# Flamingo gated block with a 15-expert layer: the first chunk's residual added on TensorE, weight splits and the second chunk's gates moved ahead

## The chip, the cores and the metric

The kernel runs on one core of a Trainium2 chip. The metric is the device time of one execution, in microseconds. Three runs of the kernel before gave 261.23, 261.86 and 266.53 us, median 261.86.

## The reference, cut to what matters

There are 4096 tokens (32 batches of 128 positions) of width 128. All is float32.

```
x = x + tanh(g_xattn) * cross(layernorm(x))          # cross: at position s, a 128x128 matrix ctx[itok[s]]
x = x + tanh(g_ffn)   * ffn(layernorm(x))
ffn(x): shared = relu(x @ sW1 + sb1) @ sW2 + sb2
        probs = softmax(x @ router_W + router_b)      # 15 experts, the top 3 keep their probability as gate
        routed = sum over experts e of gate[e] * (relu(x @ eW1[e] + eb1[e]) @ eW2[e] + eb2[e])
        shared + routed
```

All 15 experts are computed for every token and multiplied with a gate that is mostly zero. The shared branch is a sixteenth expert with gate 1.

## The kernel before, in words

**Tiling.** Eight chunks of 16 positions x 32 batches = 512 tokens, each of 4 tiles of 128 tokens. A chunk passes through: layernorm 1 (`stats1`, `means1`, `rsqrt1`, `norm1`), transpose of the normed tile (`transpose_xn`, `copy_xnT`), the product with the picked matrices (`cross`), the addition to x (`add_cross`), layernorm 2, transpose (`transpose_xn2`), a split into two float32r parts (`hi_x2`, `lo_x2`), the router, the gates (`shift_logits`, `top_three`, `sum_exps`, `gates`), their transpose (`transpose_gates`) and copy (`copy_gates`). Then come 16 steps u, one per expert: `first(c, u)`, three 512-column matmuls of x's two parts with w1's two parts into one of four z banks; the scaling (L1110) by the gate on VectorE; the split of the result into `t_hi` (ScalarE, L845) and `t_lo` (GpSimd L412, or VectorE L1119); and five steps later `second(c, u)`, three matmuls with w2's parts that add up in `y_bank`. Float32 exactness is kept by the splits: each weight, too, is split once in the prologue into `w1_hi`/`w1_lo` and `w2_hi`/`w2_lo`.

**The order of the work** is written out by hand, engine by engine. While chunk c goes through its 16 steps, the preparation of chunks c+1, c+2 and c+3 is woven in; the tables `AB_1`, `A_2`, `AB_2`, `A_3`, `LATE_4`, `LATE` (L40 to L51) give for each piece the step at which every engine takes it up. Every engine works strictly through its own list and waits on semaphores.

**Gates.** The multiplication in L1110 wants a gate as a row repeated on all 128 partitions. For that the transposed gates are copied (L800), written to HBM by SyncE (`write_gates`, L268) and read back broadcast (`spread_gates`, L278) in five groups of experts: 0-1, 2-3, 4-7, 8-10 and 11-14. Chunk 0's first four experts are spread by matmuls instead (`spread_directly`).

**SyncE's queue** also issues the loads of x (`load_x`, four per chunk), the gather of 16 matrices for each chunk (`gather`, L261, SBUF to SBUF, one DMA each) and the stores. In the main loop it does for c = 0: first half of `gather(3)`, `write_gates(1)`, four groups of `spread_gates(1)`, second half of `gather(3)`, the fifth group; from c = 1 on a `store(c - 1)` stands ahead of `write_gates(c + 1)`. x of chunks 4 to 7 is loaded ahead of that loop, once w1's splits are done, as w1 is kept raw in their place.

**The prologue.** The context matrices are transposed on TensorE through z banks and copied by ScalarE and VectorE. For chunk 0 VectorE picks 12 of the 16 matrices (L1173) and ScalarE 4 (L879). Two half-chunks then run `cross_first`, `add_first` (L970), `stats_first`, `rsqrt_first`, `norm_first`, `transpose_first`, `hi_first` and `lo_first`. TensorE is kept running by dummy transposes (`keep_awake`). `first_four` then does the first four experts with the router in the middle.

**w1's second half** (experts 8 to 15) is loaded (L306), rounded by ScalarE (`hi_w1(8, 16)`, after the direct spreads of the gates), and its low parts are made by GpSimd in pieces 4 and 5 at chunk 0's steps 4 and 5 (L398) and by VectorE at step 4 (L1125).

## Time and profile before

| | |
|---|---|
| median of three runs | 261.86 us |
| the profiled execution's own time | 262.71 us |
| its span on the core | 260.9 us |
| TensorE busy, mean granted clock | 240.7 us, 0.97 |
| VectorE, ScalarE, GpSimd busy | 187.6, 136.7, 165.1 us |
| DMA moved | 46.73 MB |

The span is what the profiler saw from the first to the last instruction; the execution's own time lies 1.8 us above it. TensorE is busy for 92% of the span, the other engines for 52 to 72%. A clock of 1.00 is the level of 2.4 GHz, 0.50 that of 1.2 GHz; a stretch's figure is a mean.

### The profile page before, as it was taken

The page shows a single profiled execution, that of the slowest core. Times are in us where ns is not written, and L with a number is a line of the kernel's source. Part 1 is how long each engine was busy: PE and PEld are TensorE (multiplying, and loading weights), DVE is VectorE, ACT ScalarE, POOL GpSimd, SP SyncE. Part 2 cuts the span into 40 slices and gives each one's busy share as a digit, 9 for nine tenths or more (in the row PEclk, how much of TensorE's full clock was granted, in tenths as well). Part 3 has the DMA queues.
Part 4 walks back from the last instruction along what each step waited for, and adds up shares of the span by engine and source line. Part 5 has one row for each costly group of instructions (what it writes and reads, how often), then busy time and mean ns, then how long its engine had stood idle before and what let it go on. Part 6 is the DMA issues. An engine that isn't in the chain of part 4 may idle for free.

```text
span 260.9 us, 4828 instructions
## 1 busy us (share of the span) xinstructions
PE 240.7 (92%) x1358; PEld 191.4 (73%) x1358; DVE 187.6 (72%) x528; ACT 136.7 (52%) x261; POOL 165.1 (63%) x182
## 2 busy tenths in 40 slices
PE   7888949999689979999999998999999999999992
PEld 7666627788468858878867886788778878887881
DVE  2597697854636958997799779985799589745661
ACT  1345865615643467446753875177626753654431
POOL 2136489845825388749674878479536964798730
PEclk9999986999959999999999999999999999999998
DMA  6993496433990169417940695059704920690101
GB/s 191 292 287 93 114 389 190 130 95 115 371 328 6 43 250 368 156 44 270 361 138 21 193 399 200 0 149 334 254 0 115 423 113 20 198 413 20 40 0 42
DMA packets 30540, 46.73 MB, mean 179 GB/s; under 512 B 4377, under 2 KB 23098, under 8 KB 28466
## 3 DMA queue, kind: packets, MB, share of 16 engines
q1 hardware_dynamic: 29936, 46.17, 53.1%
q10 hardware_dynamic: 578, 0.26, 0.4%
q8 instruction: 11, 0.18, 0.3%
q14 instruction: 15, 0.12, 0.1%
HBM read 36.73 MB, written 2.34 MB: 150 GB/s over the span
## 4 chain that ended last, share of the span: by engine, by line
PE 57%; SPq 20%; issue 9%; POOL 5%; DMA 3%; DVE 2%; ACT 1%; DVEq 0%; POOLq 0%; ACTq 0%
SPq L261 9%; PE y_bank L599 9%; PE y_bank L597 9%; PE y_bank L598 9%; PE z L568 8%; PE z L570 8%; PE z L569 8%; SPq L244 5%; POOL t_lo L412 4%; PE att_bank L491 2%; DMA gates_all<-gates_scratch 1%; DMA gates_scratch<-gatesT 1%; PE att_bank L544 1%; SPq L254 1%; PE small_bank L632 1%
## 5 line engine op out<-in xcount | busy, mean ns | idle before, releaser
L412 POOL TENSOR_TENSOR t_lo<-t_all,t_hi 128x512 fp32r<-128x512 f32 x99 | 129.0, 1316 | 58.5 <-ACT t_hi L845 57.9
L845 ACT ACTIVATE t_hi<-t_all 128x512 fp32r<-128x512 f32 x128 | 78.8, 627 | 79.2 <-DVE t_all L1110 77.8
L1110 DVE SCALAR_TENSOR_TENSOR t_all<-z,neg_b1T,gates_all 128x512 f32<-128x512 f32 x120 | 87.6, 743 | 37.8 <-PE z L570 27.7
L568 PE MATMUL z<-x_hi,w_hi 128*128 128x512 f32 x124 | 53.2, 429 | 3.9 <-POOL w_lo L398 3.9
L597 PE MATMUL y_bank<-t_hi,w_hi 128*128 128x512 f32 x128 | 51.8, 405 | 0.2 <-POOL t_lo L412 0.2
L598 PE MATMUL y_bank<-t_hi,w_lo 128*128 128x512 f32 x128 | 51.3, 401 | 0.0
L599 PE MATMUL y_bank<-t_lo,w_hi 128*128 128x512 f32 x128 | 51.3, 401 | 0.0
L570 PE MATMUL z<-x_hi,w_lo 128*128 128x512 f32 x124 | 49.7, 401 | 0.0
L569 PE MATMUL z<-x_lo,w_hi 128*128 128x512 f32 x124 | 49.5, 399 | 0.0
L568 PEld LDWEIGHTS z<-x_hi,w_hi 128*128 128x128 f32 x124 | 23.8, 192 | 10.0 <-POOL w_lo L398 4.3
L1119 DVE TENSOR_TENSOR t_lo<-t_all,t_hi 128x512 fp32r<-128x512 f32 x29 | 24.1, 831 | 8.7 <-ACT t_hi L845 8.7
L597 PEld LDWEIGHTS y_bank<-t_hi,w_hi 128*128 128x128 f32 x128 | 24.7, 193 | 6.2 <-issue 0.8
L599 PEld LDWEIGHTS y_bank<-t_lo,w_hi 128*128 128x128 f32 x128 | 24.6, 193 | 5.9
L598 PEld LDWEIGHTS y_bank<-t_hi,w_lo 128*128 128x128 f32 x128 | 24.7, 193 | 5.6
L570 PEld LDWEIGHTS z<-x_hi,w_lo 128*128 128x128 f32 x124 | 23.7, 191 | 5.6
L569 PEld LDWEIGHTS z<-x_lo,w_hi 128*128 128x128 f32 x124 | 23.9, 193 | 3.8
L754 ACT ACTIVATE xn<-x_sb,shift,rstd 128x128 f32<-128x128 f32 x28 | 12.2, 483 | 6.3 <-POOL shift L393 6.3
L742 ACT ACTIVATE xn<-x_sb,shift,rstd 128x128 f32<-128x128 f32 x28 | 12.1, 483 | 1.6 <-POOL shift L371 1.6
L361 POOL TENSOR_SCALAR var_eps<-mean_var 128x4 f32<-128x4 f32 x8 | 1.8, 227 | 11.9 <-DVE mean_var L948 11.8
L1023 DVE TENSOR_TENSOR x_lo<-flip_bank,x_hi 128x512 fp32r<-128x512 f32 x7 | 4.8, 692 | 6.0 <-ACT x_hi L777 5.9
L491 PE MATMUL att_bank<-ctx_of_pos,xnT 128*32 128x128 f32 x224 | 7.6, 276 | 1.3 <-ACT xnT L764 1.3
L364 POOL TENSOR_TENSOR rstd<-var_eps,minus_half 128x4 f32<-128x4 f32 x8 | 8.3, 1039 | 0.7
(140 smaller groups left out, 277.8 us busy)
## 6 DMA issues: line engine op xcount, KB each, us to landing
gates_all<-gates_scratch SPq DMA_DIRECT2D x16, 1024.0 KB, 7.2
ctx_of_pos<-ctxT SPq DMA_DIRECT2D x112, 64.0 KB, 3.6
gates_all<-gates_scratch SPq DMA_DIRECT2D x14, 512.0 KB, 4.7
gates_all<-gates_scratch SPq DMA_DIRECT2D x8, 768.0 KB, 9.0
gates_all<-in_ctx SPq DMA_DIRECT2D x4, 512.0 KB, 6.8
x_sb<-in_x SPq DMA_DIRECT2D x30, 64.0 KB, 2.0
out_dram<-out_sb SPq DMA_DIRECT2D x28, 64.0 KB, 1.7
x_sb<-in_L_ffn_eW SPq DMA_DIRECT2D x1, 512.0 KB, 5.8
```

Of the source, the lines that this page charges most:

```text
L244: eng.dma_start(tiles_of(c)[32 * q:32 * q + 32, :], rows).then_inc(x_loaded[c], 16)
L261: sp.dma_start(ctx_of_pos[c % 2][:, n, :], ctxT[:, bass.ds(at[n - own[0]], 1), :].rearrange("p a o -> p (a o)"))\
L412: pool.tensor_tensor(t_lo[n][:, :], t[n], t_hi[n][:, :].bitcast(F32), ALU.subtract).then_inc(t_lo_made_pool, 1)
L568: nc.tensor.matmul(zu, w1_hi[:, u, :], x2_hi[p][:, :], start=True, stop=False)
L569: nc.tensor.matmul(zu, w1_hi[:, u, :], x2_lo[p][:, :], start=False, stop=False)
L570: nc.tensor.matmul(zu, w1_lo[:, u, :], x2_hi[p][:, :], start=False, stop=True).then_inc(z_done, 1)
L597: nc.tensor.matmul(y_bank[:, :], w2_hi[:, u, :], t_hi[n][:, :], start=c == 0 and u == 0, stop=False)
L598: nc.tensor.matmul(y_bank[:, :], w2_lo[:, u, :], t_hi[n][:, :], start=False, stop=False)
L599: mm = nc.tensor.matmul(y_bank[:, :], w2_hi[:, u, :], t_lo[n][:, :], start=False, stop=ends)
L845: nc.scalar.activation(t_hi[n][:, :], t[n], ACT.Copy).then_inc(t_hi_made, 1)
L1110: nc.vector.scalar_tensor_tensor(t[n], z[u % Z_BANKS][:, :], neg_b1T[:, u:u + 1], gates_all[:, u - 1, :], ALU.max, ALU.mult).then_inc(t_re ...
L1119: nc.vector.tensor_tensor(t_lo[n][:, :], t[n], t_hi[n][:, :].bitcast(F32), ALU.subtract).then_inc(t_lo_made_dve, 1)
```

## The change: what it does

1. **Chunk 0's residual.** `scales` (the tanh) is made earlier. The picked matrices of chunk 0 are multiplied by it as they are picked. TensorE puts x into the two banks (`x_first`, two float32 matmuls with the identity) and `cross_first` adds onto them. VectorE's `add_first` is gone; statistics are read from the bank, and ScalarE copies the sum to `x_sb` (`copy_x1`). `norm_first(1)` stands ahead of `stats1(1)`.
2. **Weights.** w1's second half is loaded ahead of w2's first; ScalarE rounds it ahead of `norm1(1, 0)`; GpSimd makes its pieces 4 and 5 right after chunk 0's gates, ahead of w2's. `hi_w2(0, 8)` is cut in two. `first_four` becomes `first_two`.
3. **Chunk 1's gates** are transposed at step 12 (was 14) into `flip_bank` and copied at step 12 (was 13).
4. **SyncE.** All 16 gathers of chunk 3 stand behind chunk 1's gate write and first four spreads; x of chunks 5 to 7 is loaded at the end of c = 0.
5. **Steps.** Chunk 3's `add`, `stats2`, `rsqrt2`, `norm2` one step earlier; chunk 4's `stats1` from step 12 to 4; `LATE` from step 1 to 3; `y_add(1)` from 9 to 10.

```diff
-                sums=11, gates=11, transpose3=14, copy3=13)
+                sums=11, gates=11, transpose3=12, copy3=12)
...
-    A_3 = dict(stats1=0, means1=1, rsqrt1=2, norm1=3, transpose1=6, copy1=5, cross=7, add=9, stats2=10, rsqrt2=12,
-               norm2=13)
-    LATE_4 = dict(stats1=12, means1=13, rsqrt1=13)
-    LATE = dict(stats1=1, means1=2, rsqrt1=2)
+    A_3 = dict(stats1=0, means1=1, rsqrt1=2, norm1=3, transpose1=6, copy1=5, cross=7, add=8, stats2=9, rsqrt2=11,
+               norm2=12)
+    LATE_4 = dict(stats1=4, means1=5, rsqrt1=5)
+    LATE = dict(stats1=3, means1=4, rsqrt1=4)
...
-        return 9 if c == 1 else 7
+        return 10 if c == 1 else 7
...
+            sp.dma_start(w1_raw[:, 8:NE, :], eW1[7:E].rearrange("e d h -> d e h")).then_inc(w1_loaded[1], 16)
             sp.dma_start(w2_raw[:, 0, :], sW2).then_inc(w2_loaded[0], 16)
             sp.dma_start(w2_raw[:, 1:8, :], eW2[0:7].rearrange("e h d -> h e d")).then_inc(w2_loaded[0], 16)
-            sp.dma_start(w1_raw[:, 8:NE, :], eW1[7:E].rearrange("e d h -> d e h")).then_inc(w1_loaded[1], 16)
...
-            for c in range(X_EARLY, NCHUNK):
-                load_x(sp, c)
+            load_x(sp, X_EARLY)
             for c in range(NCHUNK):
-                if c + 3 < NCHUNK:
+                if 0 < c and c + 3 < NCHUNK:
                     gather(c + 3, range(0, POS // 2))
...
                 if c + 3 < NCHUNK:
-                    gather(c + 3, range(POS // 2, POS))
+                    gather(c + 3, range(POS // 2 if c > 0 else 0, POS))
                 if c + 1 < NCHUNK:
                     spread_gates(c + 1, range(len(GROUP) - 1, len(GROUP)))
+                if c == 0:
+                    for later in range(X_EARLY + 1, NCHUNK):
+                        load_x(sp, later)
...
-                pool.wait_ge(w2_hi_made, 1)
+                pool.wait_ge(w2_hi_made, 2)
...
             pool.wait_ge(gates_done, 1)
+            for n in range(4, len(W1_LO_POOL)):
+                lo_w1(n)
             for n in range(len(W2_LO_POOL)):
                 lo_w2(n)
...
+            def x_first():
+
+                pe.wait_ge(x_loaded[0], 16 * Q)
+                for half in range(2):
+                    nc.tensor.matmul(first_att[half][:, half * HALF:half * HALF + HALF], ident[:, :],
+                                     tiles_of(0, 2 * half, 2), start=True, stop=False)
+
...
-                                              start=True, stop=True)
+                                              start=False, stop=i == 2 * half + 1)
...
-            keep_awake(6, y_bank)
+            x_first()
             cross_first(0)
             cross_first(1)
-            keep_awake(20, z[3])
+            keep_awake(13, z[3])
...
-            first_four()
+            first_two()
+            first(0, 2)
+            first(0, 3)
...
+            def copy_x1(half):
+                act.wait_ge(first_cross, half + 1)
+                act.wait_ge(first_stats, half + 1)
+                own = slice(half * HALF, half * HALF + HALF)
+                nc.scalar.activation(tiles_of(0, 2 * half, 2), first_att[half][:, own], ACT.Copy).then_inc(first_added, 1)
+
...
             hi_w1(0, 4)
+            copy_x1(0)
+            copy_x1(1)
             hi_w1(4, 8)
             hi_first(0)
             hi_first(1)
+            hi_w1(8, 16)
             norm1(1, 0)
...
-            hi_w2(0, 8)
+            hi_w2(0, 4)
             copy_gates(0)
             copy_spread(1)
-            hi_w1(8, 16)
+            hi_w2(4, 8)
...
-            def add_first(half):
-                dve.wait_ge(first_cross, half + 1)
-                dve.wait_ge(scales_ready, 1)
-                own = slice(half * HALF, half * HALF + HALF)
-                nc.vector.scalar_tensor_tensor(tiles_of(0, 2 * half, 2), first_att[half][:, own], scales[:, 0:1],
-                                               tiles_of(0, 2 * half, 2), ALU.mult, ALU.add).then_inc(first_added, 1)
...
-                    last = nc.vector.tensor_copy(ctx_of_pos[0][:, n, :],
-                                                 ctxT[:, bass.ds(at[n], 1), :].rearrange("p a o -> p (a o)"))
+                    last = nc.vector.tensor_scalar(ctx_of_pos[0][:, n, :],
+                                                   ctxT[:, bass.ds(at[n], 1), :].rearrange("p a o -> p (a o)"),
+                                                   scales[:, 0:1], None, ALU.mult)
                 last.then_inc(picked_dve, 1)
-            add_first(0)
             stats_first(0)
-            add_first(1)
             stats_first(1)
             norm_first(0)
+            norm_first(1)
             stats1(1)
-            norm_first(1)
```

## Rows read from the trace of the kernel before

**Rows 1.** Busy time by stretch: us, busy of each engine (instructions), clock, DMA share, GB/s.
```profile
40.00:50.00 10.00, 9.94 (x46) 7.87 (x45) 7.42 (x22) 5.69 (x14) 9.60 (x11) 0.79 0.56 148
...
70.00:80.00 10.00, 8.51 (x34) 6.86 (x35) 4.27 (x13) 5.08 (x12) 3.58 (x3) 0.66 0.82 285
...
90.00:100.00 10.00, 8.19 (x38) 6.46 (x37) 6.46 (x22) 7.14 (x16) 8.74 (x13) 1.00 0.72 260
```

**Rows 2.** Timeline of TensorE: start us, length us, line, out<-in, [idle before <-releaser].
```profile
11.79 1.09 PE L447 MATMUL z<-ident,gates_all 128*128 128x128 f32 x8 [0.83 <-DMA gates_all<-in_ctx]
...
14.44 0.79 PE L473 MATMUL att_bank<-ctx_of_pos,xnT 128*32 128x128 f32 x16 [0.46 <-ACT ctx_of_pos L879]
...
21.86 0.18 PE L530 MATMUL small_bank<-router_parts,x_hi 128*128 128x32 f32 x1
...
39.44 0.79 PE L568 MATMUL z<-x_hi,w_hi 128*128 128x512 f32 x1 [3.91 <-POOL w_lo L398]
...
46.51 0.25 PE L530 MATMUL small_bank<-router_parts,x_hi 128*128 128x32 f32 x1
```

**Rows 3.** Timeline of TensorE, chunks 1 to 3.
```profile
69.22 0.50 PE L623 MATMUL y_bank<-gatesT_parts,off_rows 80*128 80x512 f32 x1 [1.47 <-DVE off_rows L1146]
...
72.88 0.79 PE L623 MATMUL y_bank<-gatesT_parts,off_rows 80*128 80x512 f32 x1 [1.17 <-ACT y_sb L817]
...
78.98 0.47 PE L568 MATMUL z<-x_hi,w_hi 128*128 128x512 f32 x1
...
97.06 0.63 PE L509 MATMUL flip_bank<-ident,xn 128*128 128x128 f32 x4 [1.81 <-ACT xn L754]
...
131.83 1.08 PE L491 MATMUL att_bank<-ctx_of_pos,xnT 128*32 128x128 f32 x32 [0.64 <-ACT xnT L764]
```

**Rows 4.** Timeline of VectorE in the prologue.
```profile
10.30 1.11 DVE L954 TENSOR_SCALAR xn<-x_sb,mean_var,rstd 128x128 f32<-128x128 f32 x4
...
13.84 1.72 DVE L1173 COPY ctx_of_pos<-ctxT 128x128 f32 x12 [0.23 <-DVE ctxT L963]
...
15.47 0.48 DVE L970 SCALAR_TENSOR_TENSOR x_sb<-att_bank,scales,x_sb 128x256 f32<-128x256 f32 x1
...
18.42 0.87 DVE L941 BATCH_NORM_STATS2 bn<-x_sb 128x6 f32<-128x128 f32 x4
```

**Rows 5.** The page's costliest groups: busy us, mean ns of one, idle before.
```profile
L1110 DVE SCALAR_TENSOR_TENSOR t_all<-z,neg_b1T,gates_all 128x512 f32<-128x512 f32 x120 | 87.6, 743 | 37.8 <-PE z L570 27.7
...
L1023 DVE TENSOR_TENSOR x_lo<-flip_bank,x_hi 128x512 fp32r<-128x512 f32 x7 | 4.8, 692 | 6.0 <-ACT x_hi L777 5.9
```

**Rows 6.** Timeline of GpSimd around the splits of the weights.
```profile
38.20 1.18 POOL L398 TENSOR_TENSOR w_lo<-x_sb,w_hi 128x256 fp32r<-128x256 f32 x1
```

**Rows 7.** Timeline of VectorE, chunk 0, steps 8 and 11.
```profile
41.12 0.75 DVE L1110 SCALAR_TENSOR_TENSOR t_all<-z,neg_b1T,gates_all 128x512 f32<-128x512 f32 x1
...
52.90 0.22 DVE L1083 TENSOR_TENSOR gates_tok<-gates_tok 128x60 fp32r<-128x60 f32 x1
```

**Rows 8.** Timeline of ScalarE: chunk 1's second norm, and its gates copied.
```profile
42.45 0.86 ACT L754 ACTIVATE xn<-x_sb,shift,rstd 128x128 f32<-128x128 f32 x2
...
59.30 0.59 ACT L800 ACTIVATE gatesT<-att_bank 16x512 f32<-16x512 f32 x1 [2.23 <-PE att_bank L544]
```

**Rows 9.** Timeline of SyncE's DMA queue: start us, issuing us, what is issued.
```profile
60.64 0.63 SPq L268 DMA_DIRECT2D gates_scratch<-gatesT  x1
...
62.78 1.78 SPq L278 DMA_DIRECT2D gates_all<-gates_scratch  x4
...
65.45 5.12 SPq L261 DMA_DIRECT2D ctx_of_pos<-ctxT  x8
...
87.60 2.78 SPq L286 DMA_DIRECT2D out_dram<-out_sb  x4
```

**Rows 10.** Timeline of VectorE: chunk 1's first product with its gates.
```profile
66.70 0.75 DVE L1110 SCALAR_TENSOR_TENSOR t_all<-z,neg_b1T,gates_all 128x512 f32<-128x512 f32 x1 [4.01 <-DMA gates_all<-gates_scratch]
```

**Rows 11.** The page's DMA issues: count, KB each, median us to landing.
```profile
ctx_of_pos<-ctxT SPq DMA_DIRECT2D x112, 64.0 KB, 3.6
```

More of the change, by code:

```diff
@@ L427, in _ @@
                 for u in range(NE):
-                    if c == 0 and u in (4, 5):
-                        lo_w1(u)
                     for f, at_step in plan(c):
@@ L506, in transpose_xn2 @@
                     pe.wait_ge(xnT_copied, c + 1)
+                if c == 2:
+                    pe.wait_ge(gatesT_parts_copied, 2)
                 pe.wait_ge(ln2_done, 2 * c)
@@ L538, in transpose_gates @@
                 pe.wait_ge(gates_done, c + 1)
-                bank = att_bank if c > 0 else small_bank
-                if 0 < c < LAST:
+                bank = gates_bank(c)
+                if c == 1:
+                    pe.wait_ge(xnT_copied, 3)
+                elif 0 < c < LAST:
                     pe.wait_ge(x1_ready, c + 1)
@@ L570, in first, with first_two @@
                 nc.tensor.matmul(zu, w1_lo[:, u, :], x2_hi[p][:, :], start=False, stop=True).then_inc(z_done, 1)
-            def first_four():
+            def first_two():
                 pe.wait_ge(first_hi, 2)
                 pe.wait_ge(w1_hi_made, 1)
-                pe.wait_ge(biases_copied, 2)
-                for u in range(Z_BANKS):
+                for u in range(2):
                     nc.tensor.matmul(z[u][:, :], w1_hi[:, u, :], x2_hi[0][:, :], start=True, stop=False)
                 router(0)
-                for u in range(Z_BANKS):
-                    if u % 2 == 0:
-                        pe.wait_ge(w1_lo_pool, u // 2 + 1)
+                for u in range(2):
+                    pe.wait_ge(w1_lo_pool, 1)
                     nc.tensor.matmul(z[u][:, :], w1_hi[:, u, :], x2_lo[0][:, :], start=False, stop=False)
@@ L879, in _ @@
                 nc.scalar.activation(ctx_of_pos[0][:, n, :],
-                                     ctxT[:, bass.ds(at[i], 1), :].rearrange("p a o -> p (a o)"), ACT.Copy)\
-                  .then_inc(picked_act, 1)
-            act.wait_ge(scales_loaded, 32)
-            nc.scalar.activation(scales[:, :], scales_in[:, :], ACT.Tanh).then_inc(scales_ready, 1)
+                                     ctxT[:, bass.ds(at[i], 1), :].rearrange("p a o -> p (a o)"), ACT.Identity,
+                                     scale=scales[:, 0:1]).then_inc(picked_act, 1)
             hi_w1(0, 4)
+            copy_x1(0)
+            copy_x1(1)
             hi_w1(4, 8)
@@ L964, in copy_ctx @@
                   .then_inc(ctx_copied_dve, 1)
-            def add_first(half):
-                dve.wait_ge(first_cross, half + 1)
-                dve.wait_ge(scales_ready, 1)
-                own = slice(half * HALF, half * HALF + HALF)
-                nc.vector.scalar_tensor_tensor(tiles_of(0, 2 * half, 2), first_att[half][:, own], scales[:, 0:1],
-                                               tiles_of(0, 2 * half, 2), ALU.mult, ALU.add).then_inc(first_added, 1)
             def stats_first(half):
                 two = (2 * half, 2 * half + 1)
-                dve.wait_ge(first_added, half + 1)
+                dve.wait_ge(first_cross, half + 1)
                 for i in two:
-                    last = nc.vector.bn_stats(bn2[:, i, :], x_sb[:, i, :])
+                    last = nc.vector.bn_stats(bn2[:, i, :], first_att[half][:, i * D:(i + 1) * D])
                 last.then_inc(first_stats, 1)
@@ L986, in norm_first @@
                 dve.wait_ge(first_rstd, half + 1)
+                dve.wait_ge(first_added, half + 1)
                 for i in two:
```

10 lines of the change are left out of this document (8 added, 2 removed).

## The prediction

> **What bounds the kernel now.** I read the busy time by stretch first: TensorE has work nearly all the time, so what can be won is where it stands still or runs at the lower clock. Two of the stretches of ten microseconds have a granted clock of 0.79 and 0.66; in the one from 90 us TensorE idles almost 2 us and keeps 1.00 [rows 1]. The timeline of TensorE then names each pause. **Pause A**, 3.91 us in chunk 0: `first(0, 8)` waits for w1's low part from GpSimd [rows 2]. **Pause B**, in chunk 1's step 4: 1.47 us for the offset rows from VectorE, then, before the clock is back, 1.17 us for ScalarE's copy of y [rows 3]. Its root stands in VectorE's timeline: the first product with chunk 1's gates waits 4.01 us for their DMA [rows 10], and everything of chunk 1 queues behind it. **Pause C**, 1.81 us at the head of chunk 2, for ScalarE's second norm of chunk 3; **pause D**, 0.64 us in chunk 3, for ScalarE's `xnT` [rows 3], and a like one a chunk later. The rest is TensorE without a gap. I give all places in the time of the run before.
>
> **Prologue.** The two adds go (0.48 us the first [rows 4], the second about the same). In exchange each of 12 picks becomes a multiplication by a value per partition. A copy took 1.72/12, by start distance 0.136 us; the nearest rows of `TENSOR_SCALAR` of that shape took 0.257 us from start to start, with two such values [rows 4]. Those are my bounds: 0 to 1.45 us more over 12. One per-partition value costs about 0.05 us: 743 ns with it against 692 ns for the plain two-operand form of 512 columns [rows 5]. Copy plus one value is 0.19 to 0.20 us, so I take +0.7 us, near the middle. The Trainium skill ("VectorE: DVE Perf Modes", section on the perf-mode tier table) puts float32 `tensor_scalar` in the same double-rate tier as `tensor_copy`. Its rule alone would make the picks cost what the copies cost; the rows show 1.11 us for four against 1.72 us for twelve, so it doesn't settle the price.
>
> Picks end at 16.2 instead of 15.5 us. From there the first half lacks one add (-0.48), the second two, but the two `rstd` of GpSimd follow each other, so `norm_first(1)` ends 0.1 us later than before. `stats1(1)`, 0.87 us with a start distance of 0.8 [rows 4], used to lie in the wait for `rstd` and now stands between `norm_first(1)` and `lo_first`. `first_two` has two matmuls fewer ahead of the router (0.5 us), so the router, which began at 21.86 [rows 2] behind those, starts when `lo_first(1)` is done, at 22.3: **+0.5 us** (bounds -0.25 by the cheap pick, +1.2 by the dear one). Nothing is charged for `x_first`: 512 float32 columns, and 16 products of a quarter of the array each took 0.79 us, as much as 512 columns would; TensorE waited there for picks anyway, 0.46 us [rows 2], and six dummy transposes go. Uncovered it would cost 0.8 us. Nor for the earlier tanh: it holds back ScalarE's copies of the context until the scale has landed, while TensorE waited 0.83 us for the last context load [rows 2]; uncovered, at most some 1 us. Nor for `copy_x1` and `hi_w1(8, 16)`, which lie in ScalarE's waits for `norm_first` and for the shift of chunk 1; uncovered, 1.05 us for the latter.
>
> **Pause A.** GpSimd loses two splits of 1.18 us from steps 4 and 5; its two w2 pieces start some 2.5 us later, behind ScalarE's second half of `hi_w2`, which costs `t_lo` of expert 1 about 1 us and eats part of the gain. `first(0, 8)` can go at once, but `second(0, 3)` behind it needs a `t_lo` that GpSimd ended at 38.20, just ahead of that split [rows 6]: 1.24 us earlier than 39.44 is all that comes there. What is late next is in VectorE's queue, full until `scale(0, 8)` at 41.12 [rows 7] with splits of w2 that don't move; behind it hang `t_hi`, the second half of `norm2(1)` (42.45 to 43.31 [rows 8]), `transpose_xn2(1)`, one `first`, one `second` and the router of chunk 1. With +0.6 from the prologue (the gates' copies sit behind `copy_xnT(1)`), transposes start at 43.9, and 0.45 + 0.7 + 0.7 later the router at 45.8 instead of 46.51 [rows 2]: **-0.7 us** net of the prologue. Bounds: +1.0, if the clock falls in what is left of the pause as it did before [rows 1], and -2.5, if the queue of VectorE runs freer.
>
> **Pause B.** Chunk 1's gates were done at 53.12 [rows 7], yet their copy began at 59.30 [rows 8], the write at 60.64 (when the queue's eight gathers were out) and the spread at 62.78 [rows 9]. Now transposing stands behind `second(0, 7)`, at about 53.0 with the -0.7, so TensorE hardly waits; the copy follows `t_hi` of expert 12, ends at about 54.3, the write goes at once, the spread 2.1 us later at 56.5, landing by 60.4 with the 3.9 us that lay between its issue and VectorE's start before [rows 9, 10]. VectorE wants it at 62.7 - 0.7 = 62.0: no wait, and 1.6 us in hand. Then in chunk 1's step 4 `offsets_of(0)` runs right after `second(0, 15)`, at 67.0. From it to `offsets_of(1)` there lie 3.66 us [rows 3], of which 0.6 was another wait: 70.1, set by ScalarE's `hi_x2`, `norm1` and `copy_y`. So 1.6 us of idle time stay, alone, and pause C shows that such a one leaves the clock up [rows 1, 3]. From there to `first(1, 7)` (6.1 us before, to 78.98 [rows 3]): a clock of 0.66 over 10 us is 3.4 us lost, less 0.6 on idle time. 1.6 of idle plus 2.8 of clock is **-4.4 us**. Bounds: -2.0 (the clock still falls), -6.
>
> **Gathers.** All 16 of chunk 3 now follow the spreads: 56.5 + 1.8 for four spreads [rows 9] + 0.9 to read the indices + 16 x 0.64 (5.12 for eight [rows 9]) = 69.4, landing at 73.0 with the median of 3.6 us from issue to landing [rows 11]. `cross(3)` comes at 78.98 - 5.1 + 1.4 = 75.3. 2.3 us in hand; cost 0. The fifth spread goes at 69.5 and is wanted after 80; the x loads behind it at nobody's cost.
>
> **Pauses C and D.** One step is 1.4 us, and chunk 4's statistics leave step 12: the norm that TensorE waited for comes 1.4 us or more earlier, **-1.8** (bounds -1.0, -1.8). `LATE` at step 3 takes 0.9 us of VectorE from in front of `scale(3, 3)`: -1.0 for both D pauses (bounds 0, -1.3). **Store of chunk 0**: it stood at 87.60 ahead of chunk 2's gate write, issuing for 2.78 us [rows 9]. `y_add` a step later puts both back by 1.8 us; the first group then lands at about the time VectorE wants it: **+0.3** (bounds 0, +1.5).
>
> **Sum**: -0.7 - 4.4 - 1.8 - 1.0 + 0.3 = -7.6 us. The profiled execution took 262.71 us, so 255.1; it lay 0.85 above the median of the runs, so I predict **254.3 us**.
>
> **Rivals.**
> *A stays.* The clock falls in the shortened pause A, the prologue costs its upper bound, D gives nothing: +1.7 and +1.0 on top: 257.0. For it: before, the clock was down from 39 to 44 us. Against: the pause comes in two parts with work between. The Trainium skill ("TensorE: Matmul & The Clock Gate", section on the clock gate) says that the throttled state is the default and that activity releases it; this trace shows the lower clock around A and B and none at C [rows 1]. Chance 0.2.
> *Cheap picks.* If a pick with one value runs like a copy, the skill's rule, the prologue gains 0.25 instead of losing 0.5, and with freer queues A gives 2 more: 251.8. Chance 0.13.
> *Slower: the gathers.* If an issue takes 1.1 us instead of 0.64 while the 2.75 MB of spreads fill the queue, the last lands 7.4 us later, at 80.4. It bites from a landing of 75.3 on; `cross(3)` then waits 5.1 us in the middle of chunk 1 and the clock falls again (2.8): 254.3 + 7.9 = 262.2, no gain at all. Against: eight gathers directly behind four spreads took 0.64 us each [rows 9]. Chance 0.05.
> *The change doesn't move the gates.* If chunk 1's gates still reach HBM at 60 us, since VectorE's or ScalarE's list holds them, B stays: 258.7. Chance 0.05.
> The forecast itself has 0.57, with 252.3 to 256.3 as its own range.
>
> **How the numbers follow.** Two in a hundred, 5.2 us, is what a measurement tells here: faster means under 256.6, slower over 267.1. The forecast and cheap picks lie under it, *A stays* just above: faster 0.79, same 0.18, slower 0.03. Range 250.8 to 257.8.
>
> **What would show it.** Right: no wait for a gates DMA before chunk 1's first product, its write at about 54 us, a granted clock of 1.00 from 62 to 80 us, no pause above 0.5 us before chunk 2's `transpose_xn2(3)`, the router of chunk 1 within 1 us of 45.8. Wrong: a pick of 0.25 us or more from start to start, a pause at `cross(3)` for a gather, a clock under 0.9 around 40 us, or VectorE waiting for chunk 2's gates behind the store.

## The result, and the profile after

The changed kernel takes 259.95 us (median of 20 runs, 256.4 to 265.6) against 263.16 us for the kernel before in 20 runs beside it: the medians lie 3.2 us apart, where I forecast 7.6 us. Every ratio in this document is formed only of those runs of each kernel that lie within 1.5% of its fastest, while the medians are of all runs; here the ratio is 0.985, 95% interval 0.9816 to 0.9884, from 12 runs with a median of 258.4 us and 17 with one of 262.6 us. That is clear of the noise, and less than the 2% that the prediction had set for "faster". The forecast of 254.3 us and the upper end of its range, 257.8 us, are both missed. The profiled execution took 257.55 us with a span of 255.8 us, at a mean clock of 0.981. The forecast put this execution at 255.1 us and the median 0.85 us below it. The execution came out 2.45 us above that, and the median 2.4 us above the execution. These are two misses with different causes. A part of the second lies in the kernel before: the 0.85 us came from three runs, whose median of 261.86 us was 1.3 us under that of the 20 runs beside the change, and against those 20 the profiled execution of before, 262.71 us, lay 0.45 us below the median and not above it.

Where the first one lies is seen by the start of each chunk's router in TensorE's timeline. The forecast's column is the start before, moved by the prediction's terms up to there. "Undisturbed" is a second profiled run of the same kernel, at a mean clock of 0.993 (`e13_change_again`); the name holds for the stretch from 20 us, as behind the rest of pause A its clock falls too (0.57 from 40 to 44 us).

| start of, us | before | forecast | after | undisturbed |
|---|---|---|---|---|
| router, chunk 0 | 21.86 | 22.3 | 22.52 | 23.05 |
| router, chunk 1 | 46.51 | 45.8 | 47.31 | 46.28 |
| router, chunk 2 | 77.31 | 72.2 | 74.01 | 72.92 |
| router, chunk 3 | 101.72 | 95.1 | 95.96 | 94.87 |
| router, chunk 4 | 128.34 | 121.7 | 124.75 | 123.96 |
| router, chunk 7 | 209.72 | 202.1 | 204.60 | 203.84 |
| end of span | 260.9 | 253.3 | 255.8 | 255.0 |

The profiled execution differs from the forecast by +0.2 us at the first row, then from row to row by +1.3 us (chunk 0 to 1), +0.3, -1.0, +2.2 (chunk 3 to 4), and -0.5 for the rest: 2.5 us. Busy time by stretch of the changed kernel (columns as in [rows 1]):

```profile
20.00:30.00 10.00, 8.41 (x40) 6.24 (x38) 6.16 (x41) 5.70 (x12) 6.28 (x10) 0.83 0.35 100
30.00:40.00 10.00, 7.94 (x57) 5.28 (x57) 7.95 (x22) 7.34 (x13) 6.65 (x9) 1.00 0.67 244
40.00:50.00 10.00, 8.50 (x38) 6.22 (x38) 7.72 (x20) 5.94 (x12) 9.60 (x10) 0.83 0.61 185
...
70.00:80.00 10.00, 8.56 (x73) 6.90 (x73) 7.43 (x33) 5.53 (x13) 8.57 (x10) 1.00 0.73 234
...
90.00:100.00 10.00, 8.82 (x47) 7.12 (x45) 7.19 (x21) 7.69 (x15) 6.67 (x6) 1.00 1.03 356
```

The 0.66 that the stretch from 70 us had before is gone: 1.00. The fall around pause A has stayed, 0.83 in the stretch from 40 us (0.79 before [rows 1]). A fall has appeared where there was none, 0.83 in the stretch from 20 us, and TensorE idles again in the stretch from 90 us, although pause C is gone. TensorE's timeline of the changed kernel names both:

```profile
22.52 0.28 PE L544 MATMUL small_bank<-router_parts,x_hi 128*128 128x32 f32 x1 [0.74 <-DVE x_lo L1015]
...
24.13 0.67 PE L597 MATMUL z<-x_lo,w_hi 128*128 128x512 f32 x1 [0.54 <-POOL w_lo L403]
24.60 0.63 PE L598 MATMUL z<-x_hi,w_lo 128*128 128x512 f32 x1
...
40.89 0.47 PE L611 MATMUL y_bank<-t_hi,w_hi 128*128 128x512 f32 x1 [2.17 <-POOL t_lo L417]
...
45.22 0.63 PE L523 MATMUL flip_bank<-ident,xn 128*128 128x128 f32 x4 [0.56 <-ACT xn L770]
...
71.56 0.50 PE L637 MATMUL y_bank<-gatesT_parts,off_rows 80*128 80x512 f32 x1 [1.44 <-ACT y_sb L839]
...
100.89 1.08 PE L503 MATMUL att_bank<-ctx_of_pos,xnT 128*32 128x128 f32 x32 [2.07 <-issue]
```

The last row is the largest new wait: `cross(4)` stands still for 2.07 us. The profile names no releaser ("issue"), but what it multiplies are chunk 4's gathers, and SyncE's queue shows when these went out:

```profile
56.17 0.36 SPq L271 DMA_DIRECT2D gates_scratch<-gatesT  x1
57.70 2.30 SPq L281 DMA_DIRECT2D gates_all<-gates_scratch  x4
61.34 10.48 SPq L264 DMA_DIRECT2D ctx_of_pos<-ctxT  x16
...
85.62 1.74 SPq L289 DMA_DIRECT2D out_dram<-out_sb  x4
87.41 0.46 SPq L271 DMA_DIRECT2D gates_scratch<-gatesT  x1
89.05 1.77 SPq L281 DMA_DIRECT2D gates_all<-gates_scratch  x4
91.71 5.11 SPq L264 DMA_DIRECT2D ctx_of_pos<-ctxT  x8
```

Chunk 1's gates are written at 56.17 and spread at 57.70 (before: 60.64 and 62.78 [rows 9]), and chunk 3's sixteen gathers behind them are met by no wait. The last eight of chunk 4 go out from 91.71 to 96.82 and `cross(4)` starts 4.07 us after that. The row of the last of them alone, and its time from issue to landing:

```profile
L264 SPq DMA_DIRECT2D ctx_of_pos<-ctxT x1: 552/552/552, 96.3 to 96.3; - x1
DMA to landing us min/median/max: 4.5/4.5/4.5
```

It lands at 100.8 us and `cross(4)` starts at 100.89: that is what it waited for. Of the kernel before, three rows of SyncE's queue and one of TensorE's timeline on which the prediction did not draw:

```profile
90.43 0.46 SPq L268 DMA_DIRECT2D gates_scratch<-gatesT  x1
92.07 1.77 SPq L278 DMA_DIRECT2D gates_all<-gates_scratch  x4
94.73 5.20 SPq L261 DMA_DIRECT2D ctx_of_pos<-ctxT  x8
```

```profile
104.50 1.08 PE L491 MATMUL att_bank<-ctx_of_pos,xnT 128*32 128x128 f32 x32
```

From the start of the write of chunk 2's gates to `cross(4)` there lay 14.07 us before, without a wait. After the change it is 13.48 us with a wait of 2.07: TensorE would have been there 11.41 us behind the write. The queue needs 13.5, so no more than 0.6 us had been in hand; by the landing of the last gather of the kernel before (issued at 99.4, landed 4.9 us later) it was 0.2 us. Now 2.66 us less lies between the write and the place where TensorE wants the gathers. Pause C lay there and is gone (1.81 us), and the write, which stands behind the store in both kernels, starts 3.48 us behind the transposing of the gates (83.93) instead of 2.74 (87.69 to 90.43).

### The profile page after: what moved, and what is told of

Its sections match the earlier page's. It is cut to its first block, busy times and chain, and to the rows that moved or that the text cites. A ratio compares the mean times of both kernels' runs of the same rounds, so it can differ in the third digit from the quotient of the medians.

```text
span 255.8 us, 4813 instructions
## 1 busy us (share of the span) xinstructions
PE 238.1 (93%) x1349; PEld 189.7 (74%) x1349; DVE 185.1 (72%) x526; ACT 138.8 (54%) x264; POOL 165.7 (65%) x182
## 4 chain that ended last, share of the span: by engine, by line
PE 79%; DVE 6%; POOL 4%; DMA 3%; issue 3%; ACT 2%; SPq 1%; DVEq 0%; POOLq 0%; ACTq 0%
PE z L584 11%; PE y_bank L611 11%; PE y_bank L612 11%; PE y_bank L613 11%; PE z L586 11%; PE z L585 11%; DMA gates_all<-in_ctx 3%; PE att_bank L503 3%; PE flip_bank L467 1%; PE att_bank L560 1%; DVE t_all L1130 1%; PE small_bank L665 1%; PE small_bank L646 1%; POOL t_lo L417 1%; PE small_bank L546 1%
## 5 line engine op out<-in xcount | busy, mean ns | idle before, releaser
L611 PE MATMUL y_bank<-t_hi,w_hi 128*128 128x512 f32 x128 | 51.2, 400 | 2.4 <-POOL t_lo L417 2.2
L612 PE MATMUL y_bank<-t_hi,w_lo 128*128 128x512 f32 x128 | 50.9, 398 | 0.0
L586 PE MATMUL z<-x_hi,w_lo 128*128 128x512 f32 x126 | 50.3, 399 | 0.0
L585 PE MATMUL z<-x_lo,w_hi 128*128 128x512 f32 x126 | 50.1, 397 | 0.0
L1139 DVE TENSOR_TENSOR t_lo<-t_all,t_hi 128x512 fp32r<-128x512 f32 x29 | 24.8, 856 | 9.1 <-ACT t_hi L867 9.1
L503 PEld LDWEIGHTS att_bank<-ctx_of_pos,xnT 128*32 128x32 f32 x224 | 5.7, 109 | 4.4 <-issue 3.3
```

The lines of the kernel that those rows point to most:

```text
L503: mm = nc.tensor.matmul(att_bank[32 * q:32 * q + 32, i * D:(i + 1) * D], xnT[:, i, 32 * q:32 * q + 32], ctx_of_pos[c % 2][:, TILES * q + i ...
L585: nc.tensor.matmul(zu, w1_hi[:, u, :], x2_lo[p][:, :], start=False, stop=False)
L586: nc.tensor.matmul(zu, w1_lo[:, u, :], x2_hi[p][:, :], start=False, stop=True).then_inc(z_done, 1)
L611: nc.tensor.matmul(y_bank[:, :], w2_hi[:, u, :], t_hi[n][:, :], start=c == 0 and u == 0, stop=False)
L612: nc.tensor.matmul(y_bank[:, :], w2_lo[:, u, :], t_hi[n][:, :], start=False, stop=False)
L1139: nc.vector.tensor_tensor(t_lo[n][:, :], t[n], t_hi[n][:, :].bitcast(F32), ALU.subtract).then_inc(t_lo_made_dve, 1)
```

## The experiments

Each was timed beside the kernel before on the same chip, and its ratio is to those runs. "Wait" is that of `cross(4)` in the profiled execution, "mean clock" the mean over all runs. With six runs or so of each, a median moves with the clocks that these runs happened to get, so the intervals between routers in the traces tell more than the medians do.

| kernel | median (lowest), us | ratio, 95% | wait | mean clock |
|---|---|---|---|---|
| the change, 20 runs | 259.95 (256.4) | 0.985, 0.982-0.988 | 2.07 | 0.974 |
| e13_change_again | 260.6 (256.8) | 0.980, 0.968-0.991 | 2.43 | 0.975 |
| e1_awake | 258.22 (256.3) | 0.984, 0.977-0.991 | 2.33 | 0.986 |
| e2_gathers | 256.66 (255.3) | 0.978, 0.971-0.985 | 1.59 | 0.985 |
| e3_yadd9 | 258.42 (255.4) | 0.987, 0.980-0.994 | 1.90 | 0.979 |
| e4_gates_only | 258.31 (258.1) | 0.986, 0.979-0.992 | none | 0.983 |
| e5_residual_only | 263.42 (260.3) | 0.996, 0.991-1.001 | none | 0.974 |
| e7_gathers16 | 257.53 (254.0) | 0.976, 0.971-0.981 | none | 0.974 |
| e8_awake_more | 257.97 (256.2) | 0.976, 0.971-0.981 | 2.27 | 0.991 |
| e9_no_residual | 257.09 (256.0) | 0.971, 0.965-0.976 | 2.15 | 0.978 |
| e10_first_four | 258.19 (256.9) | 0.979, 0.971-0.987 | 2.31 | 0.979 |
| e11_all | 254.13 (253.0) | 0.963, 0.955-0.970 | none | 0.988 |
| e12_all_no_residual | 253.92 (253.0) | 0.965, 0.959-0.970 | none | 0.990 |
| e14_weights_only | 266.13 (263.6) | 1.016, 1.008-1.023 | none | 0.962 |
| e15_gates_steps | 259.84 (256.6) | 0.982, 0.974-0.989 | 2.25 | 0.976 |
| e16_gates_steps_gathers | 255.97 (253.9) | 0.979, 0.971-0.986 | none | 0.984 |

### The wait of cross(4)

**e3_yadd9** takes the store of chunk 0 away from in front of the write.

```
-        return 10 if c == 1 else 7
+        return 9 if c == 1 else 7
```

> The changed kernel with the addition of chunk 0's output back at step 9 of chunk 1. Theory: SyncE's list is what is late (its queue is busy until 84.7 us, and the store goes at 85.6), so the earlier addition gives at most 0.9 us of the 2.07 us pause ahead of the product of chunk 4. Rival: the later addition is the cause of the pause; then the store goes 1.8 us earlier and nearly all of the pause goes with it.

The wait stays, 1.90 us. Its queue shows why: the store starts at 82.16, as early as the queue is free of gathers, and takes 2.98 us instead of 1.74, the write follows at 85.19, and `cross(4)` starts 13.60 us behind that. The step of `y_add` is worth at most 0.5 us of the wait (1.90 us against 2.07 and 2.43 in the two executions of the change).

**e2_gathers** has four gathers instead of eight left behind the spreads.

```
-                    gather(c + 3, range(0, POS // 2))
+                    gather(c + 3, range(0, 12 if c == 1 else POS // 2))
...
-                    for later in range(X_EARLY + 1, NCHUNK):
-                        load_x(sp, later)
+                    load_x(sp, X_EARLY + 1)
+                if c == 1:
+                    load_x(sp, X_EARLY + 2)
+                    load_x(sp, X_EARLY + 3)
```

> The changed kernel with SyncE's list at c = 1 altered: 12 instead of 8 of chunk 4's gathers stand ahead of the store, 4 behind the spreads, and x of chunks 6 and 7 is loaded at the end of c = 1 instead of c = 0. Theory: the 2.07 us pause ahead of the product of chunk 4 (100.89 us) is a wait for the last of its gathers, issued at 96.8. They are then out 2.5 us earlier, the pause is gone and the kernel is 2.0 us faster. Rival: the pause belongs to something else (the bank, or ScalarE's copy of the transposed tile); it stays and the time too.

SyncE's queue, then TensorE, in that kernel:

```profile
89.56 0.46 SPq L271 DMA_DIRECT2D gates_scratch<-gatesT  x1
91.19 1.77 SPq L281 DMA_DIRECT2D gates_all<-gates_scratch  x4
93.63 2.44 SPq L264 DMA_DIRECT2D ctx_of_pos<-ctxT  x4
```

```profile
102.57 1.08 PE L505 MATMUL att_bank<-ctx_of_pos,xnT 128*32 128x128 f32 x32 [1.59 <-issue]
```

The last gather has gone out at 96.07, 6.5 us behind the start of the write instead of 9.4 in the change, and yet `cross(4)` starts 13.01 us behind the write: 0.5 us is all that came of the 2.0 us expected. Where the gathers stand in the queue shows in their time to landing, first these four, then the last of them:

```profile
L264 SPq DMA_DIRECT2D ctx_of_pos<-ctxT x4: 501/509/518, 93.6 to 95.6; - x4
DMA to landing us min/median/max: 6.7/7.0/7.5
L264 SPq DMA_DIRECT2D ctx_of_pos<-ctxT x1: 509/509/509, 95.6 to 95.6; - x1
DMA to landing us min/median/max: 6.9/6.9/6.9
```

They took a median of 7.0 us, the eight in the same place of the change 5.6 us, and the change's eight ahead of the store (78.74) 1.9 us; all of the kernel before took 3.6 [rows 11]. The last lands at 102.5, and `cross(4)` starts at 102.57. So an earlier issue behind the spreads brings hardly an earlier landing. What is left is the data ahead: 2.75 MB of spreads (four DMAs) go first, in a stretch that moves 356 GB/s in the change.

**e7_gathers16** puts all sixteen ahead of the store and the write. Like e2 it also loads x of chunks 6 and 7 only at the end of c = 1, which frees the queue for them.

```
-                    gather(c + 3, range(0, POS // 2))
+                    gather(c + 3, range(0, POS if c == 1 else POS // 2))
...
-                if c + 3 < NCHUNK:
+                if c + 3 < NCHUNK and c != 1:
                     gather(c + 3, range(POS // 2 if c > 0 else 0, POS))
```

> The changed kernel with all 16 of chunk 4's gathers ahead of the store of c = 1, and x of chunks 6 and 7 loaded at the end of c = 1. With 12 of 16 ahead 1.59 us of pause stayed, though the last gather was issued at 96.1, 6.5 us ahead of the product. Theory: gathers that stand behind the four spreads of 2.75 MB land only when those have landed (5.9 us in the median, up to 7.5), so what counts is their place behind the spreads, not the time of issue. Then with none behind them the pause is gone, the interval between the routers of chunks 3 and 4 is 26.6 instead of 28.8 us, and the store and chunk 2's gates, 0.5 us later, cost nothing: 2.0 us less than the change. Rival: the last gathers still stand behind other transfers, and 1.5 us of pause stays.

SyncE's queue in that kernel (the last 14 of the 16 gathers):

```profile
74.68 9.71 SPq L264 DMA_DIRECT2D ctx_of_pos<-ctxT  x14
84.43 1.99 SPq L289 DMA_DIRECT2D out_dram<-out_sb  x4
86.47 0.46 SPq L271 DMA_DIRECT2D gates_scratch<-gatesT  x1
88.10 2.57 SPq L281 DMA_DIRECT2D gates_all<-gates_scratch  x5
```

The wait is gone, chunk 3 to 4 takes 26.59 us (28.79 in the change, 26.62 before) and the span is 252.2 us. The lowest run falls from 256.4 to 254.0 us, the 2 us that were expected. So it is their place behind the spreads that made the gathers late.

**Does pause C turn into this wait?** Three kernels build the path of the gates from before: `e4_gates_only` has chunk 1's gates at step 12 with their bank and the new order of the queue; `e15_gates_steps` adds the moved steps; `e16_gates_steps_gathers` adds the edit of e7.

```
 e4:  -                sums=11, gates=11, transpose3=14, copy3=13)
      +                sums=11, gates=11, transpose3=12, copy3=12)
 e15: -    A_3 = dict(... add=9, stats2=10, rsqrt2=12, norm2=13)
      +    A_3 = dict(... add=8, stats2=9, rsqrt2=11, norm2=12)
      -    LATE_4 = dict(stats1=12, means1=13, rsqrt1=13)
      +    LATE_4 = dict(stats1=4, means1=5, rsqrt1=5)
```

> The kernel before with chunk 1's gates at step 12 in the other bank and SyncE's order around them as in the change (parts 3 and 4), everything else as before. Theory: this alone removes pause B: no wait for a gates DMA ahead of chunk 1's first product, granted clock 1.00 from 68 to 80 us, 4.1 us from router to router (chunk 1 to 2: 26.7 instead of 30.8 us), and the pause A of 3.91 us stays. Median 4 us under the kernel before, perhaps 1 less if the product of chunk 3 or 4 now waits for its gathers. Rival: the gates are only early enough with the weight split moved too; then 1 us or less.

> The kernel before with parts 3, 4 and 5 (gates, SyncE's order, steps), prologue as before. With parts 3 and 4 alone the pauses were 1.81 us ahead of transpose_xn2(3), none ahead of chunk 4's product, and 0.65 us twice. Theory: part 5 takes the 1.81 us away, and in their place TensorE waits about 2.0 us for chunk 4's gathers: router of chunk 2 to router of chunk 4 stays at about 50.5 us (50.55 without part 5), and only the two pauses of 0.65 us are won: median 257.3 against 258.3. Rival: the gather wait comes from the prologue's or the weights' changes; then it is absent here and the median is 255.5.

> As the kernel before this one, with all of chunk 4's gathers ahead of the spreads. Theory: now part 5 pays: router of chunk 2 to router of chunk 4 takes 48.6 us, and the kernel is 2.0 us under the one before it, 255.3 us. Rival: the wait reappears at chunk 2's gates, which are written later; less than 1 us is won.

e4: pause C stays (1.81 us at 92.70) and `cross(4)`, 14.36 us behind the write at 85.79, waits for nothing. e15: pause C is gone, `cross(4)` waits 2.25 us, 13.66 us behind the write. From the router of chunk 2 to that of chunk 4 e4 takes 50.55 us and e15 50.9: what C gave was given back. e16 takes 48.82. This settles the first miss: the wait comes without the new prologue and the new split of the weights, and it goes with the gathers' place. The medians of e4 and e15 (258.3 and 259.8 us, where 257.3 was expected for e15) don't tell the two apart, as e15's runs had the lower clock. In eight kernels that have pause C removed and the gathers where the change leaves them, `cross(4)` starts 13.5 to 13.8 us behind the write; only in those with more in hand is there no wait. And e4 alone, 0.986, is worth as much as the whole change, 0.985.

### The clock

**e13_change_again** is the change once more, unedited.

> The changed kernel itself once more, beside the three others of this group on one chip. Theory: about 260 us in the median, granted clocks of single runs spread from 0.956 to 0.993 and the times with them, about 2 us for each 0.01. Rival: the earlier spread was that chip's; here the runs lie within 1.5 us.

Busy time by stretch, then TensorE's timeline, of its profiled execution:

```profile
20.00:30.00 10.00, 8.07 (x45) 5.82 (x44) 7.73 (x42) 6.94 (x15) 6.27 (x10) 1.00 0.37 105
...
40.00:50.00 10.00, 9.25 (x44) 6.91 (x45) 7.68 (x29) 5.95 (x14) 9.60 (x10) 0.83 0.54 158
```

```profile
24.65 0.50 PE L597 MATMUL z<-x_lo,w_hi 128*128 128x512 f32 x1 [0.54 <-POOL w_lo L403]
24.98 0.39 PE L598 MATMUL z<-x_hi,w_lo 128*128 128x512 f32 x1
...
39.85 0.47 PE L611 MATMUL y_bank<-t_hi,w_hi 128*128 128x512 f32 x1 [2.16 <-POOL t_lo L417]
```

The program is the same and the waits nearly so, and a matmul behind the wait for `w_lo` takes 0.39 us here and 0.63 in the other execution. With the clock up, chunk 0 to 1 is 23.23 us (24.79 there), so the router of chunk 1 is 23.2 behind chunk 0's where the forecast had 23.5. It is so although the clock is 0.57 here from 40 to 44 us: in e8 below it stays at 1.00 until 48 us, and the interval is 23.26 us. The fall behind pause A costs nothing that shows up to that router. Among the 20 runs of the change the mean clock lies between 0.956 and 0.993 and the time between 265.6 and 256.4 us; a straight line through them has 2.1 us per 0.01. The two runs at 0.993 took 256.4 and 256.6 us: the forecast plus the wait of `cross(4)`. The median lies 3.4 us above them. Between the profiled execution (0.981) and the mean of the runs (0.974) that line has 1.5 of the 2.4 us. Seen from before: the fall at 70 us alone (0.66 over 10 us of 261 [rows 1]) was 0.013 of the mean clock, and the change does take it away, and between e13 and the kernel before beside it the mean clock does rise by about that, from 0.965 (11 runs) to 0.975 (six). Against 17 runs of the kernel before in another group, 0.970, the 0.974 of the change's 20 runs is a rise of 0.004 only, so how much of the gain other falls took is not settled.

**e1_awake** and **e8_awake_more** fill holes with transposes that nothing reads.

```
 e1: +                keep_awake(6, z[3])
                      router(0)
     +                keep_awake(5, z[3])
 e8: +                    if c == 0 and u == 8:
     +                        pe.wait_ge(direct_gate_copied, 3)
     +                        keep_awake(14, flip_bank)
     ...
     +                        if c == 0 and u == 9:
     +                            keep_awake(5, flip_bank)
```

> The changed kernel with eleven dummy transposes more in the prologue: six between the first two experts' matmuls and the router, five behind the router, where TensorE waits 0.74 and 0.54 us anyway. Theory: the clock falls at about 24 us because TensorE does little between 14 and 24 us, and that costs about 1.7 us of matmul time ahead of the transposes of chunk 0's gates. Then the stretch 20 to 30 us has a granted clock over 0.95 instead of 0.83, the direct spreads begin at about 29.0 instead of 30.48, the router of chunk 1 at about 46.3 instead of 47.31, and the median falls by about 1 us. Rival: the clock falls by chance, whatever stands in these gaps; then the clock there and the median stay where they were, within 0.3 us.

> The changed kernel with the eleven dummies of the earlier experiment and with dummies in what is left of pause A: 14 between first(0, 8) and second(0, 3), 5 behind second(0, 4). Theory: what spreads the runs of the change from 256.4 to 265.6 us is the clock that falls in or after the pauses between 20 and 45 us, and it falls since TensorE does too little there. Then the mean granted clock of the runs is over 0.99 in nearly all of them, their spread under 2 us and the median at 256.5. Rival: the dummies delay real work by as much as they save, or the clock falls for another reason: then clocks of 0.97 still come up, and the median is 258 or more.

With e1 the fall at 24 us is gone (1.00 from 20 to 30 us, chunk 0 to 1 23.25 us), as expected, but the ratio, 0.984, is the change's, and this profiled execution fell later. Stretches, then TensorE's rows:

```profile
48.00:52.00 4.00, 4.00 (x15) 3.51 (x16) 3.83 (x18) 2.15 (x5) 2.79 (x3) 0.50 0.25 65
52.00:56.00 4.00, 4.00 (x16) 3.40 (x16) 0.84 (x2) 0.72 (x2) 1.28 (x1) 0.50 0.00 0
56.00:60.00 4.00, 4.00 (x47) 3.24 (x45) 0.44 (x1) 1.18 (x2) 0.00 (x0) 0.72 0.05 12
```

```profile
47.37 1.75 PE L667 MATMUL small_bank<-b1T,w_raw 128*128 128x1 f32 x10
...
52.54 2.13 PE L667 MATMUL small_bank<-b1T,w_raw 128*128 128x1 f32 x10
```

TensorE is busy without a gap for 12 us and runs at 1.2 GHz for most of them. Ahead of that lie pauses of 2.15 and 1.71 us, the router's 16- and 32-column matmuls, and then ten matmuls of one column. The change has the same ten, at 49.38, at a clock of 1.00, so they alone do not make the fall. Chunk 1 to 2 takes 31.15 us instead of 26.7: this one fall costs 4.4 us, about what taking pause B away gained. With e8's dummies in the pause as well, the six runs lie within 256.2 and 258.9 us at a mean clock of 0.991 (change: 0.974), though they leave the wait of `cross(4)`. Their median, 258.0 us, is still 1.5 us above the 256.5 expected: in the profiled execution the clock is 0.50 from 50 to 52 us, and chunk 1 to 2 takes 27.98 us. It is shown that executions of one program differ with their clock by as much as the second miss; what makes the clock fall in one execution and not in the next is not.

**e10_first_four** brings back the first four experts together; only the split of the weights stays early.

```
-                for u in range(2):
+                for u in range(Z_BANKS):
                     nc.tensor.matmul(z[u][:, :], w1_hi[:, u, :], x2_hi[0][:, :], start=True, stop=False)
                 router(0)
```

> The changed kernel with first_four as before: four experts' first matmuls ahead of the router instead of two. The router waited 0.74 us for x's low part in the change, so two more matmuls of 0.23 us each fit there. Theory (rival of the last group, after the kernel without part 1 still had a clock of 0.83 from 20 to 30 us): it is the thinned stretch from 21.8 to 24.1 us that lets the clock fall. Then the pause ahead of the router is 0.3 us, transposes of chunk 0's gates come 0.5 us earlier than in an undisturbed execution of the change (26.8 to 27.1 us), the clock of 20 to 30 us is 1.00 and the median is 1 us under the change's. Against it: the router starts no earlier and the clock falls as often as before; median as the change.

The router still starts at 22.55, the four matmuls only wait longer ahead of it (1.06 us at 21.55), and the clock is 0.83 from 20 to 30 us. My idea that two matmuls fewer let the clock fall fell with it.

### The parts by themselves

**e5_residual_only** is before plus the new residual of chunk 0 (`x_first`, `copy_x1`, the scaled picks), **e9_no_residual** the change without it.

```
-                    last = nc.vector.tensor_copy(ctx_of_pos[0][:, n, :], ...)
+                    last = nc.vector.tensor_scalar(ctx_of_pos[0][:, n, :], ..., scales[:, 0:1], None, ALU.mult)
```

> The kernel before with part 1 alone, but norm_first(1) still behind stats1(1). Theory: twelve picks take 2.44 instead of 1.72 us and both adds of 0.48 go, so the router of chunk 0 starts within 0.3 us of where it was, and the median is within 0.5 us of the kernel before. Rival: TensorE's holes are larger and the clock falls there, 1 us or more on the median.

> The changed kernel with part 1 undone: x added to chunk 0 by VectorE, picks as copies, the tanh late, 20 dummies, the second norm behind the statistics of chunk 1; the weights, gates, gathers and steps as in the change. Theory (forecast, borne out by the trace of the change: router of chunk 0 at 22.52 instead of 21.86 us): part 1 is a loss of about 0.6 us at the router and leaves more holes for the clock, so without it the median is 1 to 2 us below the change's 260.0 and the clock of 20 to 30 us is 1.00. Rival: the hole comes from the split of first_four (the two experts behind the router); then the clock still falls at 24 us in half of the runs and the median is as in the change.

e5's interval holds 1. In e9 chunk 0's router starts 1.0 us earlier, at 21.51, then there is 0.53 us of wait for `w_lo` and the clock is again 0.83 from 20 to 30 us; the lowest run is 256.0 against 256.4. Its ratio, 0.971, is below the change's, and the intervals do not touch, though it overlaps that of e13; its six runs go from 256.0 to 263.5 us with clocks from 0.989 to 0.961, and the pair e11 and e12 below shows no difference. So it is not excluded that the residual costs something in the change itself. I had expected the residual to be what makes the clock fall; it isn't.

**e14_weights_only** is before plus the earlier split of w1's second half alone.

```
-                    if c == 0 and u in (4, 5):
-                        lo_w1(u)
...
+            hi_w1(8, 16)
             norm1(1, 0)
...
-            hi_w2(0, 8)
+            hi_w2(0, 4)
```

> The kernel before with part 2 alone (w1's second half loaded, rounded and split early, w2's rounding in two, first_two for first_four). Theory: undisturbed it brings the router of chunk 1 to 24.0 us behind the router of chunk 0 instead of 24.65, 0.7 to 1.2 us off the end, but it leaves a pause of 2.1 us for t_lo where 3.9 us for w1 was and opens holes around the router, so the clock falls from 24 us on in about half of the executions and the median is within 1 us of the kernel before. Rival: pause A itself was worth what the forecast gave, and the median falls by 1.5 us or more.

It is not faster. The ratio is 1.016, but the medians of all runs, 266.1 and 264.4 us, lie only 0.6% apart, at mean clocks of 0.962 and 0.968, so a loss is not shown either. Pause A of 3.91 us [rows 2] is gone, and for it there are waits of 0.54 (23.10), 0.64 (29.45), 2.17 (39.85) and 0.70 us (44.19), with a clock of 0.83 from 20 to 30 us where before had 1.00; the router of chunk 1 comes 24.79 us behind chunk 0's, against 24.65.

**e11_all** takes the change, the gathers of e7, the dummies of e8, and ScalarE's copy of y ahead of `hi_x2` and `norm1` in chunk 1's step 4; **e12_all_no_residual** is the same without the residual.

```
-                    if u == Y_COPY and c > 0:
+                    if u == Y_COPY and c > 1:
...
+                    if c == 1 and u == Y_COPY:
+                        copy_y(0)
                     for f, at in plan(c):
                         for half in range(2):
```

> The changed kernel with all gathers of chunk 4 ahead of the spreads, the dummies in the prologue and in pause A, and copy_y(0) on ScalarE ahead of hi_x2(2) and norm1(3) instead of behind them. Theory: the last pause of chunk 1, 1.44 us ahead of offsets_of(1), is ScalarE's order alone, so it goes too; with the gathers' 2.0 us and a clock of 0.99 the sum is 258.0 (the kernel with the dummies) - 2.0 - 1.4 = 254.5 us. Rival: a pause taken away comes back at the next wait (second norm of chunk 2 or x's low part), and the median is 256.

> As the kernel before this one, but with part 1 undone (x added by VectorE, picks as copies, 20 dummies, statistics of chunk 1 ahead of the second norm). Theory: part 1 costs 0.6 us at the router of chunk 0, and the four other parts hold all the gain: 254.0 us, at most 0.6 under the kernel before this one, router of chunk 0 at 21.5. Rival: part 1 is worth its place once its holes are filled with dummies; then this kernel is 0.5 us or more slower.

They beat the kernel before by 3.8 and 3.6%, and the change beside them (e13, 2.0%) as well. TensorE has no pause before `offsets_of(1)` any more, and the largest left in chunk 0 of e11 are 0.62 and 1.18 us. Their ratios, 0.963 and 0.965, lie well inside each other's intervals: here the residual on TensorE is worth nothing that can be measured.

## Why the prediction was wrong

**Prologue: right.** VectorE's picks, in the changed kernel's timeline:

```profile
14.11 2.44 DVE L1194 TENSOR_SCALAR ctx_of_pos<-ctxT,scales 128x128 f32 x12 [0.26 <-DVE ctxT L989]
```

2.44 us against 1.72 [rows 4] is +0.72, forecast +0.7: 0.20 us from start to start with one value per partition, between 0.136 for the copy and 0.257 with two. The Trainium skill ("VectorE: DVE Perf Modes", the perf-mode tier table) has copy and `tensor_scalar` of float32 in one tier; by that alone the picks would have ended 0.7 us earlier. The router came at 22.52, forecast 22.3. Part of that is luck: in other executions with this prologue it came anywhere from 21.9 (e2) to 23.05 us (e13).

**Pause A: the term -0.7 failed**, at +0.8 in the profiled execution and -0.2 in the undisturbed one. GpSimd's two pieces of w2 came 5.2 us later instead of 2.5 (4.2 in the undisturbed one), and `second(0, 3)`, which the forecast had at 38.2, started at 40.89 (39.85) after a wait of 2.17 us:

```profile
32.73 1.45 POOL L409 TENSOR_TENSOR w_lo<-w_raw,w_hi 128x256 fp32r<-128x256 f32 x2 [3.78 <-ACT w_hi L885]
```

(27.52 before), yet, undisturbed, the router of chunk 1 comes 23.2 us behind chunk 0's. The forecast put this down to VectorE's queue; no run takes that apart. What the step left out is that the clock can fall at 24 us, behind a hole that this change makes: from router to router the profiled execution took 1.3 us more than forecast and 1.6 us more than the undisturbed one. The rival *A stays* named a fall in the shortened pause. That fall came, 0.50 from 42 to 44 us, and with it the prediction's sign of a clock under 0.9 around 40 us, but the intervals of e13 and e8 show no cost up to the router of chunk 1. The rival has neither the fall at 24 us nor the 4.4 us of the one in e1.

**From the execution to the median: the step "0.85 above the median of the runs" failed.** I had made the sum on one execution and carried its distance to the median of three runs over unchanged, -0.85 us, where +2.4 us came. Of these 3.25 us, 1.3 us is that three runs gave too low a median for the kernel before, and 1.5 us goes with the higher clock of the change's profiled execution (0.981 against a mean of 0.974).

**Pause B: right.** The write came at 56.17 where about 54 was forecast, with the router of chunk 1 1.5 us late, and it was early enough: no wait for a gates DMA before chunk 1's first product, 1.44 us left before `offsets_of(1)` (forecast 1.6), a clock of 1.00 to 80 us, and 4.1 us gained up to chunk 2's router. Of chunk 2 to 3, e4 gains a further 0.46 us that belongs to B, since the low clock had reached past that router; forecast -4.4.

**Gathers: the step "cost 0" failed.** For `cross(3)` it held: no wait. But I asked only about chunk 3's gathers, which the change moves, and not about chunk 4's, which keep their place in the queue behind the spreads while TensorE comes earlier. A wait of 1.6 to 2.4 us in nine kernels, none once the gathers go ahead of the write.

**Pause C: gone as forecast, but the 1.8 us of its term were given back** 5 us later at `cross(4)`. **D: gone as forecast**, -1.4 us over two chunks against -1.0.

**Store: the wait came, but not on TensorE.** VectorE waits for chunk 2's gates, which the prediction had named as a sign of being wrong:

```profile
93.35 0.75 DVE L1130 SCALAR_TENSOR_TENSOR t_all<-z,neg_b1T,gates_all 128x512 f32<-128x512 f32 x1 [1.94 <-ACT t_hi L867]
```

The row names `t_hi`, but the undisturbed execution has 1.66 us in this place with the gates' DMA as the releaser, and in the kernel before VectorE waits there for TensorE. TensorE does not stand still for it, so +0.3 was not due here; the write 0.7 us later took its toll in the gathers.

## What to carry over

Where a pause is taken out, take the next place where the engine meets each queue, write down what it has in hand there before the change, and subtract everything gained between. Here two rows of the kernel before, the last gather out at 99.93 and `cross(4)` at 104.50, held the missing 2 us. Behind 2.75 MB of spreads, eight gathers or four were all landed 13.0 to 13.8 us after the write; the place in the queue counted, and the time that it takes to issue them hardly did. A pause divided into several small ones isn't yet time won where the clock can fall in any of them: compare executions at the same mean clock, and give the range the distance between them.

## What the runs showed of the chip

Executions of one program on one core differ by 9 us (256.4 to 265.6), and most of that goes with the granted clock (0.993 to 0.956). A fall lasted 10 us, from 48 to 58 us in e1, while TensorE was busy all the time; it did matmuls of few columns at first, but the change does the same ones at a clock of 1.00. The Trainium skill ("TensorE: Matmul & The Clock Gate", the section on the clock gate) has activity as what releases the lower clock; the full-width matmuls of e1 at 1.2 GHz (0.50 from 48 to 56 us) agree only in part. Gathers of 64 KB took a median of 1.9 us to land with nothing large ahead of them (the change, from 78.74), and behind 2.75 MB of spreads 5.6 us for eight (the change) and 7.0 us for four (e2).
